# Second attention of a graph network: the gather and the edge layout changed, and the order of work on TensorE

### What is the reference?

```python
xl = x @ Wl + bl
xr = x @ Wr + br
e = edge_attr @ We
m = jax.nn.leaky_relu(xl[src] + xr[dst] + e, 0.2)
logits = m @ att
mx = jax.ops.segment_max(logits, dst, num_segments=n)
ex = jnp.exp(logits - mx[dst])
den = jax.ops.segment_sum(ex, dst, num_segments=n)
alpha = ex / (den[dst] + 1e-16)
out = jax.ops.segment_sum(xl[src] * alpha[:, None], dst, num_segments=n)
```

### What was edited?

The second attention gets a function of its own. The rows of a group are gathered once, for all of its items, into a ring of eight buffers made of the same memory; the indices come in a new input, loaded once. The target rows and the edge term are made with edges on the partitions, so that the gathered rows are added as they are; the sum is rectified and then turned. TensorE's step i is: expansion of item i+1, turn of item i, sum of item i-2, scores of item i, turn of the shares of item i-1. Group, ring slot and block of an item are read into registers where they are used.

```diff
+        def narrow_gat_edges(target):
...
+            ring = gath[:, :, :, :].rearrange("p a j w -> p (a j w)").rearrange("p (s j d) -> p s j d", j=SUBS, d=D)
+            V = [psum[:, s, :] for s in range(2)]
+            T = psum[:, 2, :]
+            S = [psum[:, 3 + s, :] for s in range(2)]
+            PT = psum[:, 5, :]
+            O = [psum[:, 6 + s, 0:D] for s in range(2)]
+            added, turned_rows = vs[:, 0, :], vs[:, 1, :]
...
+            def in_items(e, step):
+                loops = (ITEMS - 6) // 4
+                for i in range(-2, 3):
+                    step(i, i % 2, i // 2)
+                with e.Fori(0, loops) as k:
+                    for r in range(3, 7):
+                        step(4 * k + r, r % 2, 2 * k + r // 2)
+                for i in range(4 * loops + 3, ITEMS + 2):
+                    step(i, i % 2, i // 2)
...
+                @block.gpsimd
+                def _(pool):
+                    def landed(g):
+                        pool.wait_ge(gathered[g % 4], gathered_count(g))
+                        pool.nop().then_inc(gi_landed, 1)
+                    for g in range(GROUPS):
+                        if g >= 8:
+                            end = pool.value_load(group_end[0:1, g - 8:g - 7], min_val=1, max_val=ITEMS)
+                            hold(pool, (o_ready, before_h + end))
+                        for j in range(SUBS):
+                            pool.indirect_dma_start(
+                                out=ring[:, g % 8, j, :], out_offset=None, in_=table1,
+                                in_offset=bass.IndirectOffsetOnAxis(ap=group_idx[:, g, j:j + 1], axis=0)).then_inc(gathered[g % 4], 16)
+                        if g >= 1:
+                            landed(g - 1)
+                    landed(GROUPS - 1)
+                @block.tensor
+                def _(e):
+                    def expand(i, s, turn):
+                        b = block_of(e, i)
+                        hold(e, (hot_t_done, before + i + 1), (w_in[s], 16 * (turn + 1)))
+                        e.wait_ge(v_added, before_h + i - 1)
+                        for j in range(SUBS):
+                            o = V[s][:, j * D:(j + 1) * D]
+                            e.matmul(o, wrow[:, s, j * P:(j + 1) * P], we_parts[:, :], start=True, stop=False)
+                            for k in range(SPLIT):
+                                last = e.matmul(o, hot_t[:, s, j * P:(j + 1) * P], XR[:, bass.ds(b, 1), k, 0:D].rearrange("p a d -> p (a d)"),
+                                                start=False, stop=(k == SPLIT - 1))
+                        last.then_inc(v_ready, 1)
+                    def turn_rows(i, s):
+                        e.wait_ge(leaked, before_h + i + 1)
+                        e.wait_ge(turned_copied, before_h + i)
+                        for j in range(SUBS):
+                            last = e.transpose(T[:, j * P:(j + 1) * P], lk[:, s, j * D:(j + 1) * D], ident)
+                        last.then_inc(turned, 1)
+                    def score(i, s):
+                        e.wait_ge(turned_copied, before_h + i + 1)
+                        e.wait_ge(s_masked, before_h + i - 1)
+                        e.matmul(S[s], att_b[:, 2, :], turned_rows, start=True, stop=True).then_inc(s_ready, 1)
+                    def turn_shares(i, s):
+                        e.wait_ge(p_ready, before_h + i + 1)
+                        e.wait_ge(pt_copied, before_h + i)
+                        for j in range(SUBS):
+                            last = e.transpose(PT[:, j * P:(j + 1) * P], pm[:, s, j * P:(j + 1) * P], ident)
+                        last.then_inc(pt_ready, 1)
+                    def summed(i, s):
+                        slot = e.value_load(groups_blocks[0:1, bass.ds(i, 1), 4], min_val=0, max_val=7)
+                        e.wait_ge(pt_copied, before_h + i + 1)
+                        e.wait_ge(acc_done, before + i - 1)
+                        for j in range(SUBS):
+                            last = e.matmul(O[s], pt[:, s, j, :], ring[:, bass.ds(slot, 1), j, :].rearrange("p a d -> p (a d)"),
+                                            start=(j == 0), stop=(j == SUBS - 1))
+                        last.then_inc(o_ready, 1)
+                    def step(i, s, turn):
+                        if is_item(i + 1):
+                            expand(i + 1, 1 - s, turn + s)
+                        if is_item(i):
+                            turn_rows(i, s)
+                        if is_item(i - 2):
+                            summed(i - 2, s)
+                        if is_item(i):
+                            score(i, s)
+                        if is_item(i - 1):
+                            turn_shares(i - 1, 1 - s)
+                    target.tensor(e)
+                    in_items(e, step)
...
+                @block.scalar
+                def _(a):
+                    def shares(i, s):
+                        a.wait_ge(neg_max_new, before + i + 1)
+                        a.wait_ge(acc_done, before + i - 1)
+                        a.wait_ge(pt_ready, before_h + i - 1)
+                        a.activation(pm[:, s, :], sm[:, s, :], ACT.Exp, bias=NEGM[:, 0:1], accum_out=ZI[s][:, 0:1]).then_inc(p_ready, 1)
+                        a.wait_ge(max_step, before + i + 1)
+                        a.activation(SCL[s][:, 0:1], DM[:, 0:1], ACT.Exp).then_inc(scl_ready, 1)
+                    def copy_rows(i):
+                        a.wait_ge(turned, before_h + i + 1)
+                        a.wait_ge(s_ready, before_h + i)
+                        a.activation(turned_rows, T, ACT.Copy).then_inc(turned_copied, 1)
+                    def mask(i, s, turn):
+                        a.wait_ge(rel_in[s], 16 * (PAIRS + turn + 1))
+                        a.wait_ge(s_masked, before_h + i - 1)
+                        a.activation(neg[:, s, :], rel[:, s, :], ACT.Abs, bias=row_mask[:, :], scale=MASK).then_inc(negs, 1)
+                    def copy_shares(i, s):
+                        a.wait_ge(pt_ready, before_h + i + 1)
+                        a.wait_ge(o_ready, before_h + i - 1)
+                        a.activation(pt[:, s, :, :].rearrange("p j n -> p (j n)"), PT, ACT.Copy).then_inc(pt_copied, 1)
+                    def step(i, s, turn):
+                        if is_item(i - 1):
+                            shares(i - 1, 1 - s)
+                        if is_item(i):
+                            copy_rows(i)
+                        if is_item(i + 1):
+                            mask(i + 1, 1 - s, turn + s)
+                        if is_item(i - 1):
+                            copy_shares(i - 1, 1 - s)
...
+                    def make_hot_t(i, s, turn):
+                        v.wait_ge(rel_in[s], 16 * (PAIRS + turn + 1))
+                        v.wait_ge(v_ready, before_h + i - 1)
+                        v.tensor_scalar(hot_t[:, s, :], rel[:, s, :], row, None, ALU.is_equal).then_inc(hot_t_done, 1)
+                    def add_rows(i, s):
+                        g = group_of(v, i)
+                        slot = v.value_load(groups_blocks[0:1, bass.ds(i, 1), 4], min_val=0, max_val=7)
+                        v.wait_ge(gi_landed, g + 1)
+                        v.wait_ge(v_ready, before_h + i + 1)
+                        v.wait_ge(leaked, before_h + i)
+                        v.tensor_tensor(added.rearrange("p (j d) -> p j d", d=D), V[s].rearrange("p (j d) -> p j d", d=D),
+                                        ring[:, bass.ds(slot, 1), :, :].rearrange("p a j d -> p (a j) d"), ALU.add).then_inc(v_added, 1)
+                        v.wait_ge(v_added, before_h + i + 1)
+                        v.wait_ge(turned, before_h + i - 1)
+                        v.scalar_tensor_tensor(lk[:, s, :], added, 0.2, added, ALU.mult, ALU.max).then_inc(leaked, 1)
+                    def add_sums(i, s):
+                        b = block_of(v, i)
+                        v.wait_ge(scl_ready, before + i + 1)
+                        v.wait_ge(p_ready, before_h + i + 1)
+                        v.wait_ge(acc_done, before + i)
+                        v.wait_ge(o_ready, before_h + i + 1)
+                        a_b = acc[:, bass.ds(b, 1), :].rearrange("p a d -> p (a d)")
+                        z_b = zsum[:, bass.ds(b, 1), 0:1].rearrange("p a h -> p (a h)")
+                        v.scalar_tensor_tensor(a_b, a_b, SCL[s][:, 0:1], O[s], ALU.mult, ALU.add)
+                        v.scalar_tensor_tensor(z_b, z_b, SCL[s][:, 0:1], ZI[s][:, 0:1], ALU.mult, ALU.add).then_inc(acc_done, 1)
+                    def new_max(i, s):
+                        b = block_of(v, i)
+                        hold(v, (negs, before + i + 1), (p_ready, before_h + i), (s_ready, before_h + i + 1))
+                        v.tensor_tensor_reduce(out=sm[:, s, :], in0=S[s], in1=neg[:, s, :], scale=1.0, scalar=-4 * MASK,
```

(93 more changed lines are left out.)

### Where does the old version spend its time?

How to read it: one execution, slowest core, us unless ns; L and a number is a source line. 1 busy time by engine, 2 the same in 40 slices (tenths; PEclk the granted TensorE clock), 3 DMA queues, 4 the chain that set the end, 5 groups by cost and what they waited for, 6 DMA issues and landing times. The chain is left out here.

```text
span 5219.3 us, 93550 instructions
## 1 busy us (share of the span) xinstructions
PE 3998.3 (77%) x20700; PEld 3156.8 (60%) x20793; DVE 2642.7 (51%) x6184; ACT 1604.0 (31%) x3137; POOL 2544.8 (49%) x2650
## 2 busy tenths in 40 slices
PE   6999999766666657777767676676777688888887
PEld 4666666544444346666556666566666477777774
DVE  6777777655555532223322222332233577777775
ACT  3555555444444421111111111111111333333334
POOL 4555555356666455555355555455553244444440
PEclk7999999889999955555555555555555799999998
DMA  3333333222222221111111111111111233333330
GB/s 103 90 91 90 90 91 90 70 55 65 67 65 66 53 54 49 49 50 48 49 48 50 48 49 49 49 50 48 51 49 35 86 97 94 98 94 97 94 96 16
DMA packets 300265, 349.98 MB, mean 67 GB/s; under 512 B 105856, under 2 KB 232067, under 8 KB 299939
## 3 DMA queue, kind: packets, MB, share of 16 engines
q0 software_dynamic: 98528, 229.12, 16.2%
q1 hardware_dynamic: 182817, 92.67, 7.0%
q10 hardware_dynamic: 18850, 27.42, 1.8%
HBM read 332.87 MB, written 16.07 MB: 67 GB/s over the span
## 5 line engine op out<-in xcount | busy, mean ns | idle before, releaser
L988 POOL DMA_INDIRECT gath<-source_rows_narrow,idx x1176 | 1144.1, 973 | 1000.4 <-SPq L973 473.7
L1016 PE MATMUL psum<-hot,pm 128*128 128x128 f32 x2928 | 758.3, 441 | 608.7 <-ACT pm L1071 561.1
L1016 PEld LDWEIGHTS psum<-hot,pm 128*128 128x128 f32 x2928 | 651.5, 327 | 699.3 <-ACT pm L1071 348.9
L1071 ACT ACTIVATE pm<-vs 128x512 f32<-128x512 f32 x366 | 230.4, 629 | 1882.2 <-DVE vs L1041 1496.7
L1006 PE MATMUL psum<-gine_lin,ea 32*128 32x128 f32 x2928 | 757.1, 436 | 27.8 <-DMA ea<-in_edge_attr 23.6
L1147 POOL DMA_INDIRECT gath<-source_rows,idx_all x416 | 416.0, 1000 | 665.4 <-DVE vs L1269 495.1
L1006 PEld LDWEIGHTS psum<-gine_lin,ea 32*128 32x128 f32 x2928 | 650.1, 323 | 113.6 <-issue 63.2
L756 POOL DMA_INDIRECT gath<-source_rows,idx_all x488 | 468.4, 960 | 450.1 <-PE psum L803 335.2
L756 POOL DMA_INDIRECT gath<-source_rows_narrow,idx_all x488 | 460.8, 944 | 338.2 <-remote 153.8
L1041 DVE TENSOR_TENSOR vs<-psum,gath 128x512 f32<-128x512 f32 x366 | 253.2, 692 | 683.9 <-issue 291.4
L786 PE MATMUL psum<-lk,att_b 128*128 128x512 f32 x732 | 404.0, 637 | 139.7 <-issue 91.2
(11 more groups left out here) (238 smaller groups left out, 5745.6 us busy)
## 6 DMA issues: line engine op xcount, KB each, us to landing
rel<-rel_rows SPq DMA_DIRECT2D x244, 128.0 KB
ea<-in_edge_attr_tiles SPq DMA_DIRECT2D x416, 64.0 KB
ea<-in_edge_attr ACTq DMA_DIRECT2D x366, 64.0 KB
gath<-source_rows_narrow,idx POOLq DMA_INDIRECT x1176
gath<-source_rows,idx_all POOLq DMA_INDIRECT x904
rel<-quad_rel_rows SPq DMA_DIRECT2D x104, 128.0 KB
gath<-source_rows_narrow,idx_all POOLq DMA_INDIRECT x488
source_rows<-ACC SPq DMA_DIRECT2D x12, 512.0 KB, 2.9
```

The lines of the kernel that those rows point to most:

```text
L988: pool.indirect_dma_start(out=gath[:, slot, j, 0:D], out_offset=None, in_=table1, in_offset=bass.IndirectOffsetOnAxis(ap=idx[:, slot, j:j ...
L1016: last = e.matmul(O[s], pm[:, s, j * P:(j + 1) * P], hot[:, s, j, :], start=(j == 0), stop=(j == SUBS - 1))
L1071: a.activation(pm[:, s, :], vs[:, s, :], ACT.Relu).then_inc(gi["msg"], 1)
```

### What were the times without the change?

| what | before |
|---|---|
| time, median of 3 runs (lowest to highest) | 5213.4 us (5206.61 to 5218.93) |
| the profiled execution's own time | 5221.1 us |
| its span | 5219.3 us |
| granted TensorE clock, mean over the span | 0.769 |
| busy in the span: PE, DVE, ACT, POOL | 3998.3, 2642.7, 1604.0, 2544.8 us |
| first and last gather of the second attention issued at | 1034.6 and 1799.9 us |

### What was expected?

The prediction took a ring through all engines, 6.1 us an item, to bound the second attention. With it broken, VectorE and TensorE meet at 5.8 us, 34 us less over 122 items: 5179 us, range 5120 to 5232 us.

### Faster or slower?

New time over old: 1.0233, so slower.

| what | before | after |
|---|---|---|
| time, median of 8 runs (lowest to highest) | 5213.24 us (5198.37 to 5218.93) | 5332.95 us (5319.42 to 5345.6) |
| ratio after to before, 95% interval | | 1.0233 [1.0218, 1.0249] |
| span of the profiled execution | 5219.3 us | 5322.8 us |

The kernel became 2.3% slower, about 120 us. The first lines of the page of after: busy time and share of the span of each engine.

The account below looks back on a forecast made before the run.

Parts of the forecast that it names:

- the ring: Second attention before: copy of shares, turn, target rows, addition, idling, rectification, scores, next copy; 6.1 us an item, to be broken.
- The gathers saved: Second attention: gathers fall from 488 to 392, about 120 us of GpSimd, off the path with eight buffers.
- The cut products: TensorE's expansion in the second attention: sixteen short products, estimated at 0.2 us more an item.
- VectorE's register loads: Second attention: four an item for one double load, about 2.0 us, partly hidden; VectorE 5.7 us an item.
- The sum: Second attention: TensorE 5.4 us, VectorE 5.7 us, taken as 5.8 us an item; 122 x 0.28 = 34 us less.
- The head: Start of the second attention: it and the end change by a few microseconds.
- The way to the other side: VectorE's four loads unhidden, 2.6 us; with TensorE waits 6.5 us an item, 5265 us; slower by over 0.2%: 0.19.

Follow-up runs that it names:

- the last two kernels of the table: Kernel before without second-attention gathers after its first four items, expansion products cut to sixteen: ratio 0.9848; changed kernel with gathers of groups 4 to 7 later: 1.0219.

### Why was the prediction wrong?

Forecast was 5179 us (5120 to 5232); measured was a ratio of 1.0233, some 120 us slower.

The main cause: the new order meets two costs side by side, and each alone puts an item above the 6.1 us of the old one. One is its own computing: with the gathers of the second attention taken out an item takes 6.5 us in the new order and 5.0 us in the old (77 and 100 items in 500 us). The other is the gathers: with VectorE's register loads moved, the new order's own computing falls to 5.8 us, below 6.1 us, and yet with the gathers in an item takes 6.8 us. With both costs in it takes 6.9 us. That is 0.85 us more in each of 122 items, 103 us, and a head that is 23 us longer; the stage as a whole grew by 127 us.

Why the gathers hold the new order at 6.8 us and the old one at 6.1 us is not settled. The new order's further computing of 5.8 - 5.0 = 0.8 us, on top of the gathers' 1.0 to 1.1 us, would give it. So would GpSimd's own round: a burst of four gathers takes 4.7 us in both kernels, and the next burst began 1.4 us later in the old and 2.1 us later in the new. In the new one the wait for a free slot stands behind a register load on GpSimd, and the next gather came 0.75 us after the sum had ended even where nothing else was late. No run takes that load out, and none cuts the products with the gathers in.

Point by point:

- **What bounds the kernel before.** The prediction saw a ring of copy, turn, target rows, addition, rectification and scores through all engines, 6.1 us long, and held the gathers to be off the path. This is the step that failed first. Without gathers the old kernel takes 5.0 us an item and is 126 us faster, because those that wait otherwise see TensorE's turns and sums 1.7 to 2 us late. A copy of the shares that comes 1.1 us after the scores have started was counted as a link of the ring. It was that lateness, with "remote" beside it in the profile, and a new order did not break it. GpSimd's rows showed the hold: from 1150 to 1800 us it stood idle for "remote" 139.9 us, or 1.3 us an item; a burst of four gathers, 4.7 us, and the 1.4 us to the next one make up the 6.1 us.
- **The gathers saved.** There are 392 in place of 488, and GpSimd is busy 85 us less in them. That this was off the path was argued from a deeper ring of buffers, and the 98 bursts that remain still hold the items. No run takes the saving by itself; with all gathers gone the changed kernel gains 37 us, and with the register loads moved as well 120 us, down to the time of the kernel before.
- **The cut products.** Forecast were 0.2 us for sixteen short products in place of four. Done alone in the old order without gathers, the cut makes them 1.78 us long in place of 1.14 us and the item 0.5 us longer.
- **VectorE's register loads.** This term was too small: forecast was a VectorE of 5.7 us an item, with 2.0 us of loads; without the gathers an item takes 6.5 us, of which VectorE is busy 3.3 us. The pauses at the loads are 1.7, 0.35 and 0.7 us. Two loads behind a 0.15 us operation hide nothing. Moved behind 0.69 us operations, they brought the item from 6.5 to 5.8 us without gathers, and from 6.9 to 6.8 us with them, where the time did not change.
- **What is left.** Between the cut products in the old order (5.5 us) and the changed kernel without gathers and with its loads moved (5.8 us) lie 0.3 us. TensorE's second register load, 1.0 us of idling at VectorE's moved double load, and the new order are all in it; no run separates them.
- **The sum.** 5.8 us an item was forecast for the whole kernel. It is what the changed kernel reaches only without gathers and with the loads moved, and then it takes the time of the kernel before.
- **The head.** It was called a few microseconds. It is 23 us longer: the deeper ring starts with thirty-two gathers in place of sixteen, while TensorE makes the target rows. With sixteen held back the first addition came 23 us earlier. By the first sum 12 us of that were lost again, as the held gathers ran, and the time of the whole kernel did not change by more than its noise.
- **The way to the other side.** An item of 6.5 us through unhidden loads and 5265 us were named for it, with 0.19 for slower. The item without gathers took just that time; the gathers' hold was missing in it.

TensorE's granted clock also fell. It was 0.99 on average from 1110 to 1610 us before and 0.93 after, so part of the stretch ran at 1.2 in place of 2.4 GHz. Where the trace was looked at, it was 0.61 from 1646 to 1650 us, after TensorE had paused for 2.17 us up to 1644.76 us. With the register loads moved it was 0.98, and an item still took 6.8 us. In the changed kernel without gathers it was 0.90, and the one item looked at in which it fell took 6.25 us from masking to masking, no longer than its neighbours. No run takes the clock by itself, so its share in the 6.9 us stays open.

### What carries over to other kernels?

Before an order is changed to break a ring, measure the stage with the suspected bystander taken out: one run without the gathers would have shown that 1.1 of 6.1 us were theirs and that the old order needed only 5.0 us. A row whose releaser is "remote" and that starts long after the reported end of what it waits for can be a cost of its own and not a link of the chain, as it was here. When two costs of near the same length run side by side, an edit to either alone shows little: here 37 us and nothing, where both together gave 120 us. Make both before giving one up.

### What did the runs show of the hardware?

- TensorE's completions are seen late by others while GpSimd's indirect gathers run: 1.9 us in the item shown, none in an item without gathers, 0.03 us in the old kernel without them. In the item shown the waiters start 1.3 us after the last gather of the burst ended (1604.91 to 1606.21 us). ScalarE's and VectorE's own results are not late in these rows. Which path they share is not shown. The Trainium skill says of the ports of SBUF that "PE and ACT never wait on anyone" (SBUF — State Buffer, Who interferes with whom). The rows do not contradict it as to reading, since by the profile TensorE's sum took the same 1.06 us with the gathers in and without them; what waited here was the sight of what TensorE had finished, 1.9 us.
- Two register loads in a row cost VectorE 1.7 us behind a 0.15 us operation; one costs 0.35 us behind an operation of 0.69 us and 0.7 us behind one of 0.35 us.
- Sixteen products of 128 columns take 1.8 to 1.9 us, four of 512 columns 1.14 us, for the same columns.
- The chips differ: the kernel before took 5211.7 us on one and 5118.63 us on another, 1.8% apart, which is almost the whole effect studied here. The ratios above are each taken on one chip. The stage of the last two kernels of the table is set beside spans of another chip.
